# Outer products of an interaction layer turned over: projection as weight, bias in the relu

### What does this kernel compute?

```python
xk = x = e                                         # (2048, 16, 256)
for i in range(3):
    z = einsum('bfe,bge->bfge', x, xk).reshape(B, 256, 256)
    z = swapaxes(z, 1, 2)
    z = relu(einsum('bcl,oc->bol', z, Ws[i]) + bs[i][None, :, None])
    z = sum(z, axis=-1)                            # (B, 16)
    outs.append(z)
    xk = broadcast_to(z[:, :, None], (B, 16, 256))
h = concatenate([*outs, dense_ctx], axis=1)        # (B, 64)
y = relu(relu(h @ W_top1 + b_top1) @ W_top2 + b_top2) @ W_top3
```

### What was edited?

- In a round the projection `proj_b` is now the weight and `z_wide` moves, all 512 columns at once: four multiplies in place of eight. The output's partitions are now (f, o) and its columns (sample, g); they were sample and field group, and (f, o).
- The four bias multiplies of each round, the bf16 parts of the bias and the ones go. The bias is one number per partition in the relu. VectorE's round of layer 2 takes max(x, -b) and adds; the bias so missing is added with one factor in the copy of the transposed features (`bias_all`).
- The fold sums over f by `fold_sel`, 128 columns at a time; the reduction gives (o, sample), and a transpose by VectorE, waiting for it, writes it to `z_cat`, whose columns are reordered (dense features first).
- The waits for `z_wide` come earlier: for k=0 within the sums of that slot, for k=1 ahead of the round's first multiply.
- `POOL_THREE` goes from two to four steps of eight: GpSimd multiplies 20 of a group's 256 blocks, it was 18.

```diff
-POOL_THREE = (2, 6)
+POOL_THREE = (0, 2, 4, 6)
...
-            def reduce_fields(k, g):
+            def reduce_fields(k, g, src):
 
                 dve.wait_ge(fold_done[k], g + 1)
-                nc.vector.tensor_reduce(z_cat[:, g, (k + 1) * F:(k + 2) * F],
-                                        outer_ps[:, FOLD_BANK[k], 0:P].rearrange("p (f o) -> p o f", o=F),
-                                        AX.X, ALU.add).then_inc(z_ready[k], 1)
+                nc.vector.tensor_reduce(z_sum[:, k, :], src.rearrange("p (r a) -> p r a", r=R), AX.X, ALU.add).then_inc(z_summed[k], 1)
+                dve.wait_ge(z_summed[k], g + 1)
+                if k == 1:
+                    dve.wait_ge(z_ready[0], g + 1)
+                nc.vector.transpose(z_cat[:, g, Z_AT[k + 1]:Z_AT[k + 1] + R], z_sum[:, k, :]).then_inc(z_ready[k], 1)
...
-                nc.scalar.activation(relu_k[:, k, q, :, :, :].rearrange("p j h n -> p (j h n)"),
-                                     outer_ps[:].rearrange("p j n -> p (j n)"), ACT.Relu).then_inc(outer_relu, 1)
+                nc.scalar.activation(relu_k[:, k, q, :, :].rearrange("p j n -> p (j n)"), outer_ps[:].rearrange("p j n -> p (j n)"),
+                                     ACT.Relu, bias=bias_k[:, k:k + 1]).then_inc(outer_relu, 1)
...
                             for s in range(ROWS // 2):
+                                if (c, odd, s) == (1, 1, 1) and (g := group_at(k, ROUNDS[0])) is not None:
+                                    pe.wait_ge(z_wide_in, 16 * (g + 1))
...
-                b = bias_wide[:, k, :].rearrange("p (h n) -> p h n", h=1).broadcast_to([P, HALF_G, F * F])
-                for j in range(J):
-                    if q == 0 and j == 0:
-                        pe.wait_ge(proj_ready if k == 0 else z_ready[0], g + 1)
+                for j in ((2, 3, 0, 1), (0, 1, 2, 3))[k]:
+                    if q == 0 and j == 2 and k == 0:
+                        pe.wait_ge(proj_ready, g + 1)
+                    if q == 0 and j == 0 and k == 1:
+                        pe.wait_ge(z_wide_ready[1], g + 1)
+                    if q == 0 and j == 2 and k == 1:
+                        at_least(pe, h1_ready, H1 * g)
                     if q == 0 and j == 1 and k == 0:
                         at_least(pe, z_ready[1], g)
-                    if q == 0 and j == 2 and k == 1:
-                        at_least(pe, h1_ready, H1 * g)
-                    if q == 0 and j == 3 and k == 0:
-                        pe.wait_ge(z_wide_in, 16 * (g + 1))
-                    if q == 0 and j == 3 and k == 1:
-                        pe.wait_ge(z_wide_ready[1], g + 1)
-                    nc.tensor.matmul(outer_ps[:, j, :], ones_sb[j * R:(j + 1) * R, :], b[j * R:(j + 1) * R, :, :],
-                                     start=True, stop=False)
-                products_of_round(k, g, q, [outer_ps[:, j, :] for j in range(J)])
+                    last = outer_product(k, g, q, j, outer_ps[:, j, :])
+                last.then_inc(outer_done, 1)
...
-            def products_of_round(k, g, q, banks):
-
-                y = proj_b[:, g % PT_RING, :].rearrange("p (f k o) -> p k f o", f=F, k=2)
-                for h in range(HALF_G):
-                    for j in range(J):
-                        last = nc.tensor.matmul(banks[j][:, h * F * F:(h + 1) * F * F],
-                                                z_wide[j * R:(j + 1) * R, k, q * HALF_G + h, :],
-                                                y[j * R:(j + 1) * R, k, :, :], start=False, stop=h == HALF_G - 1)
                 last.then_inc(outer_done, 1)
 
+            def outer_product(k, g, q, j, out):
+
+                y = proj_b[j * R:(j + 1) * R, g % PT_RING, :].rearrange("p (n k) -> p k n", k=2)
+                return nc.tensor.matmul(out, y[:, k, q * HALF_F * F:(q + 1) * HALF_F * F],
+                                        z_wide[j * R:(j + 1) * R, k, :, :].rearrange("p q n -> p (q n)"), start=True, stop=True)
...
+            def add_round(k, q, out, first, final):
+
+                for n in range(G4):
+                    for j in range(J):
+                        last = nc.tensor.matmul(out[j * R:(j + 1) * R, :], fold_sb[:], relu_k[:, k, q, j, n * P:(n + 1) * P],
+                                                start=first and n == 0, stop=final and n == G4 - 1)
+                return last
```

More of the change, by code:

```diff
@@ L8 @@
 FP32 = mybir.dt.float32
-BF16 = mybir.dt.bfloat16
 INT32 = mybir.dt.int32
@@ L47 @@
 FIRST_ROWS = 4 * PAIR
-HALF_G = 2
-TURNS = G4 // HALF_G
+TURNS = 2
+HALF_F = F // TURNS
 PROJ, Z0_FIN, TURN_P, Z0_DIAG, Z0_SUM = 11, 9, 12, 9, 10
@@ L75 @@
 CAT = 3 * F + DENSE
+Z_AT = (DENSE, DENSE + F, DENSE + 2 * F)
 PROJ_BANK, FOLD_BANK, H1_BANK = 0, (0, 1), 2
@@ L88, in at_least, with build @@
         eng.wait_ge(sem, value)
-def build(nc, tables, ids_t, ident, w_cols, biases, bias_rows, bias_parts, w_proj, own_field, row_mask,
+def build(nc, tables, ids_t, ident, w_cols, biases, bias_fo, bias_cat, w_proj, own_field, row_mask,
           sample_mask, fold_sel, dense_b, w_top1, b_cols1, w_top2, b_cols2, w_top3, y_out):
@@ L110, in build @@
         z0_diag = sb("z0_diag", [P, P])
-        z_cat = sb("z_cat", [P, GROUPS, CAT])
+        z_cat = sb("z_cat", [P, GROUPS, CAT + R - F])
+        z_sum = sb("z_sum", [P, 2, R])
         z_wide = sb("z_wide", [P, 2, G4, R * 4])
         proj_b = sb("proj_b", [P, PT_RING, F * 2 * F])
-        relu_k = sb("relu_k", [P, 2, TURNS, J, HALF_G, F * F])
+        relu_k = sb("relu_k", [P, 2, TURNS, J, F * R])
         ids_sb = sb("ids_sb", [P, TILES + 2], INT32)
@@ L121, in build @@
         bias_twice = sb("bias_twice", [P, 1])
[L122 to L131, removed]
+        bias_k = sb("bias_k", [P, 2])
+        bias_less = sb("bias_less", [P, 1])
+        bias_feat = sb("bias_feat", [P, 1])
+        bias_all = sb("bias_all", [P, 1])
         own_sb = sb("own_sb", [P, F])
@@ L153, in build @@
         consts_in = sem("consts_in")
-        bias_in_done = sem("bias_in_done")
         later_in = sem("later_in")
@@ L159, in build @@
         rows_ready = sem("rows_ready")
-        ones_ready = sem("ones_ready")
-        bias_ready = sem("bias_ready")
+        bias_less_ready = sem("bias_less_ready")
+        bias_all_ready = sem("bias_all_ready")
         gathered = [sem(f"gathered{j}") for j in range(EMB_RING)]
@@ L183, in build @@
         fold_done = [sem(f"fold_done{k}") for k in range(2)]
+        z_summed = [sem(f"z_summed{k}") for k in range(2)]
         z_ready = [sem(f"z_ready{k}") for k in range(2)]
@@ L200, in build @@
         h1_ready_dve = sem("h1_ready_dve")
-        N_CONSTS, N_BIAS, N_LATER, N_TOP = 2, 2, 5, 6
+        N_CONSTS, N_LATER, N_TOP = 4, 5, 6
         N_OTHER = 3
@@ L243, in _ @@
             sp.dma_start(ids_sb[:], ids_t).then_inc(ids_in, 16)
-            sp.dma_start(bias_in[:], bias_rows).then_inc(bias_in_done, 16)
-            sp.dma_start(parts_sb[:], bias_parts).then_inc(bias_in_done, 16)
             sp.dma_start(ident_sb[:], ident).then_inc(ident_in, 16)
@@ L248, in _ @@
             sp.dma_start(bias_sb[:], biases).then_inc(consts_in, 16)
+            sp.dma_start(bias_k[:], bias_fo).then_inc(consts_in, 16)
+            sp.dma_start(bias_feat[:], bias_cat).then_inc(consts_in, 16)
             sp.dma_start(wp_sb[:], w_proj).then_inc(later_in, 16)
@@ L254, in _ @@
             sp.wait_ge(gathered[2], PAIR * 16)
-            sp.dma_start(z_cat[:, :, 3 * F:], dense_b).then_inc(top_in, 16)
+            sp.dma_start(z_cat[:, :, 0:DENSE], dense_b).then_inc(top_in, 16)
             sp.dma_start(w1_sb[:], w_top1).then_inc(top_in, 16)
@@ L269, in _ @@
                     diagonal = bass.AP(z.tensor, z.offset + j * R * F * R, [[F * R + 4, R], [R * 4, G4], [1, 4]])
-                    sp.dma_start(diagonal, z_cat[j * R:(j + 1) * R, g, 0:F].rearrange("p (q a) -> p q a", q=G4)).then_inc(z_out, 16)
+                    sp.dma_start(diagonal, z_cat[j * R:(j + 1) * R, g, Z_AT[0]:Z_AT[0] + F].rearrange("p (q a) -> p q a", q=G4)).then_inc(z_out, 16)
                 sp.wait_ge(z_out, J * 16 * (g + 1))
@@ L280, in _ @@
         def _(pool):
-            nc.gpsimd.memset(ones_sb[:], 1.0).then_inc(ones_ready, 1)
             nc.gpsimd.memset(z_wide[:, 0, :, :].rearrange("p q n -> p (q n)"), 0.0).then_inc(zeros_ready, 1)
@@ L326, in z_spread @@
                     pool.wait_ge(outer_done, ROUND_NO[1, g - 1, TURNS - 1] + 1)
-                z = z_cat[:, g, F:2 * F].rearrange("p (q u a) -> p q u a", q=G4, u=1)
+                z = z_cat[:, g, Z_AT[1]:Z_AT[1] + F].rearrange("p (q u a) -> p q u a", q=G4, u=1)
                 m = sample_sb[:].rearrange("p (q r a) -> p q r a", q=1, a=1)
@@ L340, in _ @@
                 half_shift(slot + 1)
+                if (g := group_at(slot, Z_BUILD)) is not None:
+                    z_spread(g)
                 gather(slot + 1 + LEAD, 1)
@@ L344, in _ @@
                     z0_spread(g)
-                if (g := group_at(slot, Z_BUILD)) is not None:
```

(102 more changed lines are left out.)

### Where does the old version spend its time?

One profiled execution on the slowest core, in us unless ns is written; L12 is line 12 of the kernel. 1 busy time (PEld: TensorE's weight loads), 2 busy tenths in 40 slices (PEclk: granted clock), 3 DMA queues, 4 the chain that ended last, 5 costly groups with the idle time before them and its releaser, 6 DMA issues.

```text
span 564.6 us, 19182 instructions
## 1 busy us (share of the span) xinstructions
PE 536.8 (95%) x8160; PEld 331.5 (59%) x8160; DVE 524.9 (93%) x234; ACT 404.4 (72%) x1217; POOL 452.8 (80%) x548
## 2 busy tenths in 40 slices
PE   2776899999999999999999999999999999999997
PEld 1433455666656566665656666565666656566566
DVE  5899899999999999999999999999999999999752
ACT  3575685877878687787868688786877778687743
POOL 6899999897988989798897979889897988988100
PEclk9999999999999999999999999999999999999999
DMA  3622323232232322223232222323232222322000
GB/s 91 172 73 70 91 67 92 63 72 81 67 80 65 96 58 75 79 66 81 64 96 58 69 85 67 79 65 96 58 76 76 64 82 68 91 63 63 17 2 2
DMA packets 27974, 40.67 MB, mean 72 GB/s; under 512 B 16880, under 2 KB 17264, under 8 KB 27888
## 3 DMA queue, kind: packets, MB, share of 16 engines
q0 software_dynamic: 12288, 33.57, 21.0%
q1 hardware_dynamic: 15600, 5.87, 4.7%
HBM read 38.77 MB, written 0.66 MB: 70 GB/s over the span
## 4 chain that ended last, share of the span: by engine, by line
PE 84%; POOL 7%; issue 4%; DVE 3%; DMA 1%; ACT 1%; POOLq 0%; DVEq 0%
PE sum_ps L701 39%; PE turn_ps L681 11%; PE outer_ps L776 9%; PE outer_ps L799 6%; PE sum_ps L716 4%; PE outer_ps L788 4%; POOL emb L291 4%; PE outer_ps L760 3%; DVE prods L237 2%; PE outer_ps L824 2%; POOL prods L304 1%; POOL prods L237 1%; PE outer_ps L808 1%; PE sum_ps L724 1%; PE sum_ps L710 1%
## 5 line engine op out<-in xcount | busy, mean ns | idle before, releaser
L237 DVE TENSOR_TENSOR prods<-turn_ps,emb_t 128x3360 f32<-128x3360 f32 (+2 forms) x126 | 452.7, 3608 | 11.9 <-ACT emb_t L518 10.1
L291 POOL DMA_INDIRECT emb<-tables,rows_sb x256 | 252.1, 985 | 44.1 <-issue 36.2
L701 PE MATMUL sum_ps<-prods,w_sb 128*32 128x272 f32 x4096 | 263.0, 398 | 1.1 <-POOL prods L237 1.0
L701 PEld LDWEIGHTS sum_ps<-prods,w_sb 128*32 128x32 f32 x4096 | 121.0, 110 | 96.0 <-issue 14.3
L545 ACT ACTIVATE relu<-sum_ps,bias_twice 128x120 f32<-128x120 f32 x256 | 91.6, 368 | 92.9 <-PE sum_ps L701 92.3
L304 POOL TENSOR_TENSOR prods<-emb_t 128x256 f32<-128x256 f32 x128 | 95.4, 746 | 32.1 <-ACT emb_t L518 30.0
L517 ACT COPY emb_t<-turn_ps 128x512 f32<-128x512 f32 (+1 forms) x126 | 75.7, 601 | 39.1 <-PE turn_ps L681 19.9
L681 PE MATMUL turn_ps<-ident_sb,emb 128*128 128x128 f32 x502 | 83.2, 288 | 9.2 <-issue 3.7
L237 POOL TENSOR_TENSOR prods<-emb_t 128x224 f32<-128x224 f32 (+1 forms) x128 | 83.9, 655 | 2.1
L556 ACT ACTIVATE relu_k<-outer_ps 128x2048 f32<-128x2048 f32 x44 | 83.8, 1904 | 2.2 <-PE outer_ps L776 2.2
L535 ACT ACTIVATE prods<-emb_t 128x512 f32<-128x512 f32 x128 | 83.7, 654 | 0.2
(11 more groups left out here) (99 smaller groups left out, 288.7 us busy)
## 6 DMA issues: line engine op xcount, KB each, us to landing
emb<-tables,rows_sb POOLq DMA_INDIRECT x256
z_wide<-z_spread SPq DMA_DIRECT2D x15, 256.0 KB
z_spread<-z_cat SPq DMA_DIRECT2D x60, 2.0 KB
w_sb<-w_top SPq DMA_DIRECT2D x1, 512.0 KB
z_spread<-z_wide SPq DMA_DIRECT2D x2, 256.0 KB
w_sb<-w_top SPq DMA_DIRECT2D x1, 256.0 KB
ids_sb<-ids_t SPq DMA_DIRECT2D x1, 129.0 KB, 2.2
z_cat<-dense_b SPq DMA_DIRECT2D x1, 128.0 KB
```

The source lines that it names most:

```text
L237: eng.tensor_tensor(out, every, shifted, ALU.mult).then_inc(done, 1)
L291: nc.gpsimd.indirect_dma_start(out=emb[:, k % EMB_RING, t * E:(t + 1) * E], out_offset=None, in_=tables, in_offset=bass.IndirectOffsetOnAx ...
L701: last = nc.tensor.matmul(sum_ps[s * 2 * F:(s + 1) * 2 * F, k % 2, 0:SUM_COLS], w_sb[:, c, odd, :], x[:, c, 2 * s + odd, :, :], start=c == ...
```

### What were the times without the change?

| what | before |
|---|---|
| median of three runs | 565.79 us |
| profiled execution | 566.43 us |
| its span | 564.6 us |
| TensorE busy | 536.8 us (95%), 8160 instructions |
| VectorE busy | 524.9 us (93%), 234 instructions |
| ScalarE busy | 404.4 us (72%) |
| GpSimd busy | 452.8 us (80%) |
| granted TensorE clock | 1.00 of full speed throughout |

### What did the forecast say?

TensorE was taken to bound the kernel; relieved, it would leave VectorE as limit near 32.4 us a group plus 0.1 us of waits. About 0.4 us a group, 6 us in all, plus 1 us at the end gave 559 us, 555 to 564.

### Did it help?

New time over old: 1.0091, so slower.

The kernel became slower: 571.04 us (median of four runs, 569.55 to 571.53) against 565.76 us, ratio 1.0091 with a 95% interval of 1.0071 to 1.0111. The profiled execution took 569.55 us, its span is 567.6 us (it was 564.6 us).

A forecast was written before the change was run, and what follows sets the result against it.

The forecast's parts named there:

- TensorE sets the pace: Where the change acts, TensorE, busy without a gap from 300 to 400 us, was taken to bound a group of 32.93 us.
- The 0.1 us allowed for VectorE's waits on ScalarE: In each group, 0.1 us of remaining waits on ScalarE, allowed on top of VectorE's work of near 32.4 us.
- TensorE's saving, 1.32 us a group: Dropping four bias multiplies in each of four rounds a group would cut TensorE's need from 32.93 to 31.61 us.
- The 0.33 us that the chain gave to the bias multiplies of a round: Time of a round's four bias multiplies on the chain of waits, 0.33 us, all expected to go.
- the 1 us counted at the end: At the kernel's end, six rounds lose their bias multiplies with little beside them: about 1 us gained.
- VectorE's work: Per group 32.19 us, less 0.24 us for blocks moved to GpSimd, plus 0.4 to 0.5 us for transposes: near 32.4 us.
- The way to a slower kernel that was named: VectorE's transposes cost 0.7 us each with their wait: 33.37 us a group, about 573 us; slower had chance 0.11.
- The stall on `z_wide`: TensorE waits for GpSimd's `z_wide`, now ahead of the whole round, and loses part of the gain; no size given.

### Why was the prediction wrong?

The prediction was 559 us, 555 to 564; measured were 571.04 us against 565.76 us.

- **What bounds the kernel.** "TensorE sets the pace", read from TensorE being counted busy for all of 100 us, is the step that failed. With the bias multiplies alone taken out of the kernel before, it took 565.71 us against 565.49 us: the work counted as gain did not shorten a group. The pace is set by a circle of waits: VectorE's products release the transposes and sums on TensorE, these release ScalarE's relus and copies, ScalarE releases the fold on TensorE and the next products on VectorE. That ScalarE's relus and its copy lie on it is shown by the runs in the next point; the places of VectorE's products and TensorE's sums are read from the chain of waits. The trace of the kernel before had the waits of the circle, each short and once or twice in every group.
- **The main cause of the slow-down: a bias operand on ScalarE, which the prediction didn't count at all.** The 128x2048 relu of a round went from 1906 to 2009 ns and the copy of the transposed features from 320 to 428 ns, when they began to read a bias per partition. Three relus and one copy a group do so, 0.42 us together, and a group went from 32.93 to 33.23 us. A column of zeros as bias in these operations of the kernel before, and nothing else, gave 570.11 us against 565.34 us; the change without these operands took 565.52 us. The Trainium skill (ScalarE: Activation LUTs, section "What ACT_TABLE_LOAD costs") states that each operand of one value per partition adds about 93 ns to an activation, about 1990 ns in all at 2048 columns. The traces are near that: 2009 ns for the relu, 103 ns more with the operand for it and 108 ns for the copy, and 0.09 us less in the chain (1.77 for 1.86 us) when the relu's operand is left out.
- **The 0.1 us allowed for VectorE's waits on ScalarE was mis-sized.** VectorE was to become the limit at 32.4 us of work and 0.1 us of waiting a group. Its products waited for ScalarE 0.70 us a group in the kernel before (8.4 us in 12 groups) and 0.89 us in the kernel after (10.7 us). They did not wait less when TensorE had less to do: with the bias multiplies alone taken out it was 9.5 us. Work of 32.30 us and this wait make 33.19 of the 33.23 us that a group takes.
- **TensorE's saving, 1.32 us a group, was mis-sized as well.** The 0.33 us that the chain gave to the bias multiplies of a round is not what goes with them. From its first multiply to the next transposes a round lasted 1.18 us with them, 1.08 us without them, and 1.08 to 1.13 us as four wide multiplies. That is about 0.1 us a round, at most 0.4 us a group. Nor did the 1 us counted at the end appear: from the last transpose of a projection to the last instruction the kernel before took 29.3 us and the kernel after 29.2 us, where ScalarE's relus of 128x1024 now took 1.11 us for 1.02 us.
- **VectorE's work was forecast well, in part by luck, and beside the point.** Forecast were 32.4 us of work a group, the trace gives 32.30 us. A transpose was to take 0.1 to 0.15 us and its wait as much again; it took 0.212 us and waited about 0.03 us, so that two misses cancel, 0.49 us a group for 0.4 to 0.5 us. (The estimates as given add up to 0.4 to 0.6 us.) In the kernel before, the same transposes alone made 565.94 us against 565.49 us: VectorE waits for ScalarE before some of its products, and takes most of them into that wait. The way to a slower kernel that was named, transposes of 0.7 us, did not happen.
- **The stall on `z_wide`** that was to eat part of the gain is not the main cause: the change without the bias operands keeps the earlier waits and is back at 565.52 us. In the 12 groups between 100 and 500 us of the kernel after TensorE waited once for `z_wide`, 0.5 us for the part that comes through DRAM; for the part that GpSimd builds, the one named, it waited once before that, 1.1 us.
- **What stays open:** the bias operands alone account for 4.8 of the 5.3 us; the remaining half microsecond is within the spread of the runs of the changed kernel (569.55 to 571.53 us), and was not taken apart. A group grew by 0.30 us for 0.42 us of longer operations; where the rest went was not followed. And in the second half of a group TensorE's own path may be as long as the one over VectorE: the runs show that shortening it alone gains nothing, not that it has room.

### What carries over to other kernels?

An engine that is busy without a gap need not be what sets the pace, when others wait for it and it for them once in every period: take out the work that is to be saved, alone, before the rest is rebuilt, and look for short waits that come back exactly once a period. Count every operation of a change on every engine on the circle, also on one with 24% of idle time: 0.1 us on ScalarE four times a group outweighed everything that TensorE gave back. Moving a bias from TensorE into an activation was not free here, although the activation was there anyway.

### What did the runs show of the hardware that was not expected?

- Reading a bias per partition costs a ScalarE operation about 0.1 us at both widths read: 1906 to 2009 ns at 128x2048, 320 to 428 ns at 128x128, for zeros as for real biases (2005 and 425 ns).
- VectorE's max-and-add of 128x2048 took 2342 ns with its scalar read per partition, 2281 ns with a constant.
- Four bf16 multiplies of 32x512 ahead of the eight fp32 products of a round add 0.10 us to it (1.18 for 1.08 us), though the chain of waits gives them 0.33 us. Eight products of 256 columns take 1.08 us, and so do four of 512 columns in most rounds (1.13 us in some).
